# 52 dummy products at the beginning in place of 36, in a gated cross-attention and look-up-table FFN kernel

**Profile.** How to read it: one execution, slowest core, us unless ns; L and a number is a source line. 1 busy time by engine, 2 the same in 40 slices (tenths; PEclk the granted TensorE clock), 3 DMA queues, 4 the chain that set the end, 5 groups by cost and what they waited for, 6 DMA issues and landing times. The chain is left out here.

```text
span 294.2 us, 7160 instructions
## 1 busy us (share of the span) xinstructions
PE 240.5 (82%) x2646; PEld 167.3 (57%) x2646; DVE 242.9 (83%) x507; ACT 206.5 (70%) x388; POOL 153.4 (52%) x287
## 2 busy tenths in 40 slices
PE   5999416666876658797999999989999989979996
PEld 5665104344544335565666756756756755758975
DVE  3369898899398987999799899989989989996513
ACT  0423409876675666668979989988997997996333
POOL 1337555575247433786757457538528544344330
PEclk9999955775555758689999999999999999999999
DMA  7549999899999999989979999999999999987001
GB/s 246 170 174 194 182 314 256 220 237 187 225 224 188 226 232 225 188 169 192 146 162 203 209 235 176 182 255 194 243 187 181 209 201 217 221 180 145 18 2 37
DMA packets 164630, 56.27 MB, mean 191 GB/s; under 512 B 159474, under 2 KB 162676, under 8 KB 163956
## 3 DMA queue, kind: packets, MB, share of 16 engines
q1 hardware_dynamic: 162016, 53.71, 92.9%
q10 hardware_dynamic: 2580, 2.10, 2.3%
HBM read 13.85 MB, written 2.11 MB: 54 GB/s over the span
## 5 line engine op out<-in xcount | busy, mean ns | idle before, releaser
L859 DVE TENSOR_SCALAR_CACHE_REDUCE ctxT_sb<-S 128x1024 f16<-128x1024 f32 x128 | 152.6, 1218 | 17.9 <-PE S L1068 17.2
L665 ACT ACTIVATE work<-S,ebias 128x1024 uint16<-128x1024 f32 x86 | 95.5, 1113 | 29.5 <-DVE ctxT_sb L859 17.2
L1068 PE MATMUL S<-keysT,qT 64*128 64x512 f16 x256 | 55.4, 432 | 30.4 <-ACT work L665 20.7
L665 ACT ACTIVATE spread<-S,ebias 128x1024 uint16<-128x1024 f32 x42 | 46.5, 1110 | 4.0 <-DVE ctxT_sb L859 3.9
L1068 PEld LDWEIGHTS S<-keysT,qT 64*128 64x128 f16 x256 | 12.4, 94 | 50.8 <-ACT work L665 26.9
L850 DVE TENSOR_SCALAR marks<-spread,group_sb 128x1280 bf16<-128x1280 bf16 (+3 forms) x60 | 34.5, 615 | 0.8 <-PE S L1179 0.8
L539 POOL TENSOR_TENSOR vT<-vT 128x256 f32<-128x256 f32 x21 | 15.3, 727 | 37.7 <-ACT vT L700 37.7
L515 POOL TENSOR_TENSOR parts<-parts 128x160 f32<-128x160 f32 (+3 forms) x30 | 16.2, 540 | 34.2 <-ACT parts L674 34.2
L1138 PE MATMUL B<-yT,wg 128*128 128x128 f32 x144 | 25.2, 297 | 1.2 <-ACT vT L700 0.6
L1179 PE MATMUL S<-pickers,marks 128*128 128x48 bf16 (+1 forms) x536 | 23.5, 203 | 0.1
L1179 PEld LDWEIGHTS S<-pickers,marks 128*128 128x128 bf16 (+1 forms) x536 | 21.1, 110 | 3.1 <-issue 1.8
(11 more groups left out here) (173 smaller groups left out, 454.2 us busy)
## 6 DMA issues: line engine op xcount, KB each, us to landing
spread<-idx_dram SPq DMA_DIRECT2D x2, 688.0 KB
spread<-idx_dram SPq DMA_DIRECT2D x4, 344.0 KB
idx_dram<-idx SPq DMA_DIRECT2D x3, 344.0 KB, 4.2
ctxT_sb<-ctxT SPq DMA_DIRECT2D x2, 512.0 KB, 4.4
out<-x_sb SPq DMA_DIRECT2D x8, 128.0 KB, 2.1
spread<-idx_dram SPq DMA_DIRECT2D x3, 320.0 KB
x_sb<-x ACTq DMA_DIRECT2D x1, 896.0 KB, 14.0
spread<-idx_dram SPq DMA_DIRECT2D x1, 736.0 KB
```

The lines of the kernel that those rows point to most:

```text
L665: nc.scalar.activation(probs[pair_buffer(p)][:, j, :], score_buffer(u)[:, :], ACT.Exp, bias=ebias[u % 3][:, :], scale=-1.0, accum_out=psum ...
L859: nc.vector.tensor_scalar(junk[:, u % 2, :], score_buffer(u)[:, :], math.log(PMAX), None, ALU.add, ALU.min, accum_out=ebias[u % 3][:, :]). ...
L1068: last = nc.tensor.matmul(score_buffer(u)[:, c * HALF:(c + 1) * HALF], qT[t % 2][c * R:(c + 1) * R, h, :], keysT[c * R:(c + 1) * R, h, :], ...
```

**Old kernel.**

| what | before |
|---|---|
| median of 3 runs (lowest, highest) | 299.43 us (296.51, 300.27) |
| profiled execution: its time, its span | 295.92 us, 294.2 us |
| busy: TensorE matmul, weight loads | 240.5 us (82%), 167.3 us (57%) |
| busy: VectorE, ScalarE, GpSimd | 242.9 us (83%), 206.5 us (70%), 153.4 us (52%) |
| mean granted clock of TensorE | 0.877 |

**Task.**

```python
def _L0_xattn_ref(x, cond, Wq, bq, Wkv, bkv, Wp, bp):
    B, N, C = x.shape
    H, hd = (NUM_HEADS, HEAD_DIM)
    q = (x @ Wq + bq).reshape(1, B * N, H, hd)
    kv = (cond @ Wkv + bkv).reshape(1, -1, 2, H, hd)
    k, v = (kv[:, :, 0], kv[:, :, 1])
    ...
    q = _fq_sym(q, axis=-1)
    k = _fq_sym(k, axis=-1)
    v = _fq_sym(v, axis=2)
    attn = jnp.einsum('bhqd,bhkd->bhqk', q, k)
    attn = jax.nn.softmax(attn.astype(jnp.float32), axis=-1)
    attn = _fq_unsigned(attn, axis=-1)
    out = jnp.einsum('bhqk,bhkd->bhqd', attn, v)
    out = jnp.transpose(out, (0, 2, 1, 3)).reshape(B, N, C)
    return out @ Wp + bp

def _L0_ffn_ref(x, lut, gate_idx, up_idx, down_idx):
    gate = _ghost_linear(x, gate_idx, lut)      # lut[idx], then x @ w.T
    up = _ghost_linear(x, up_idx, lut)
    h = jax.nn.silu(gate) * up
    return _ghost_linear(h, down_idx, lut)

x = x + jnp.tanh(g_xattn[0]) * _L0_xattn_ref(_layernorm(x, axis=-1), ctx_2048, ...)
x = x + jnp.tanh(g_ffn[0]) * _L0_ffn_ref(_layernorm(x, axis=-1), ...)
```

**Change tried.** The count of dummy products at the beginning is raised from 36 to 52. Nothing else differs.

```diff
@@ -73,7 +73,7 @@
     ROUND = 1.5 * 2.0 ** 23
     QMAX, PMAX, SMIN = 127.0, 255.0, 1e-8
     EPS = 1e-5
-    WARM = 36
+    WARM = 52
     LAG = 6
     TOUCH = 6
 
```

**Outcome.** The edit cost 0.68% of the run time.

52 dummies make the kernel slower: 299.0 us median (297.19 to 303.09, 20 runs) against 298.08 us (294.45 to 300.27, 20 runs) of 36 dummies beside it, ratio 1.0068 with a 95% interval of 1.0035 to 1.0101, which is about 2.0 us. The ratio leaves out the runs over 1.5% above the fastest of their kernel, and the medians, which differ by 0.92 us, are of all runs. The profiled execution took 298.63 us, with a span of 296.9 us, against 295.92 and 294.2 us before.

The account below looks back on a forecast made before the run. The first scores were taken to wait for the key and query transposes, the later units to be paced by VectorE, ScalarE and transposing DMAs. The sum was 299.4 - 1.9 = 297.5 us, range 294.3 to 300.3 us.

Parts of the forecast that it names:

- 16 more dummies end inside the wait for the key weights and delay nothing: Start of TensorE: sixteen more dummies take 1.8 us, ending near 7.8, before the key weights land at 8.00 us.
- They close the gap, and the clock rises before or in the key blocks: Key blocks on TensorE: closing the 2.02 us idle gap gives full speed by the second block, 1.8 us per block.
- The first scores gain 1.5 to 2 us: First scores, at 40.08 us before: 1.5 to 2 us earlier if the clock rises early, nothing if it doesn't.
- Of this 1.9 us reach the end, 299.4 - 1.9 = 297.5 us: Whole kernel: some gain is lost among the 128 units, yet 1.9 us come off 299.4, giving 297.5 us.
- The strongest way to the other side: Units behind the earlier start: shifted against index loads and clock changes, a transpose's wait outweighs the gain; 301 us, no separate chance.

**Why the prediction was wrong.**

The transpose lands 6.57 us after its issue in place of 4.62, TensorE waits 2.83 us in place of 0.87, and units 24 to 28 take 11.08 us in place of 8.76. Those 2.3 us turned a lead of 1.2 us into a loss, in the one profiled execution of each kernel; the kernel became slower by 0.68% (2.0 us, interval 0.35 to 1.01%).

That the fetch delays this transpose is shown: of eleven traces the three with a fetch between its issue and its landing, all with 52 dummies, have it landed after 6.57, 6.29 and 6.26 us, the other eight after 4.53 to 4.71 us. In those three units 24 to 28 take 11.08, 11.23 and 11.66 us. That the count and not the dummies' time makes the kernel slower has two runs behind it. With 9 dummies of 512 columns, the time of 36 at another count, the kernel took 302.65 us, ratio 1.0163 (1.01 to 1.0226). With 36 dummies of 185 columns, the time of 52 at the count of 36, it took 298.11 us, ratio 1.001 (0.9964 to 1.0057), with a wait of 0.95 us and 9.03 us for units 24 to 28. That this one wait is what the 0.68% consist of is the likeliest reading and not shown: see what stays open.

Over ten traces (all but the one with 340 products added), of the transposes of probabilities issued behind 145 us, the 92 with a fetch starting within the 3 us after their issue landed 5.21 us after it on average, the other 318 after 4.42 us: a fetch costs the transpose that it meets 0.8 us on average. On how the fetches come about, the Trainium skill (Runtime: NRT & Kernel Launch, Instruction fetch mechanics) says that instruction memory is refilled in blocks of 16 KiB or 256 instructions, over a DMA queue that the sequencer drives itself, and that crossing a block is mostly hidden. The traces agree on the block (16,384 bytes in each packet of the profile's instruction queue). On the cost they add something: it may be hidden from TensorE's own sequencer, but it isn't from a transpose that is under way, which landed up to 2 us later.

**Step by step.**

1. *16 more dummies end inside the wait for the key weights and delay nothing.* Right: they were expected to end near 7.8 us and ended near 7.5. The key products began at 7.47 us instead of 8.00, since the weights landed earlier in that execution (7.1 us), with no idle time between.
2. *They close the gap, and the clock rises before or in the key blocks.* Right in the trace: 1.95 and 1.99 us for blocks that had taken 3.75 and 3.78. The clock rose at 7.47 us instead of 17.3, and before either rise TensorE had been busy. Wrong in that the one profiled execution was taken for the rule: with 36 dummies and the third matrix's index loads cut to 16 columns the clock rose at 6.5 us, and the first block took 1.97 us; with 9 dummies of 512 columns, as long as 36, it rose at 5.3 us. So in part of the executions of the kernel before there was nothing to gain. The Trainium skill (TensorE: Matmul & The Clock Gate, Part 1: The HAM clock gate) says that the activity monitor runs freely and does not begin anew with the kernel, so that the moment of the rise moves from run to run. The traces with 36 dummies agree that it moves: 6.5 and 17.3 us.
3. *The first scores gain 1.5 to 2 us, as the waits of the key transposes for VectorE, 2.0 us in all, go away.* The size was near, 2.3 us (40.08 to 37.74), but by luck. The waits did fall from 2.0 to 0.3 us, and the four key transposes became only 0.3 us shorter (12.19 to 11.92 us). Of the rest, 1.1 us are the queries' transpose, whose issue took 1.65 us in place of 2.73, and 0.8 us an earlier start of the key transposes (22.82 to 22.01). That start hangs on an index load and lay anywhere between 20.54 and 22.91 us in the eleven traces, 22.91 with the same 52 dummies, so it is not the change's.
4. *Of this 1.9 us reach the end, 299.4 - 1.9 = 297.5 us.* This is the step that failed. The prediction expected some of the 1.5 to 2 us to be lost among the units, and then put nearly all of it into the sum. It took the gain at the first scores for a gain at the end, in a stretch whose DMA queue had no room. The lead of 4.3 us at the first maximum was 1.2 us at unit 16: SyncE's queue is held by the loads and stores of the indices, and the value transposes, issued 4.7 us earlier, took 6.09 us in place of 2.91. With the value transposes put ahead of the second spreading load they took 2.62 us, and the kernel was still at 1.0059 (1.0007 to 1.0111): the queue's work only moves. With 36 dummies of 185 columns, which give the lead without the 32 instructions, the lead of 4.0 us was gone at unit 16 and the kernel gained nothing measurable (1.001, 0.9964 to 1.0057). By these runs the term should have been about 0 and not 1.9 us.
5. *The strongest way to the other side: a transpose's wait returns more than the start gave, 301 us.* The wait was named rightly, its cause was not. It was put down to a shifted start against index loads and clock; the wait that was found comes with a shifted fetch, a term that the sum did not have. That the clock sets the time between 40 and 125 us is not supported either: with 340 more dummies the granted clock was 0.82 there in place of 0.54, and the kernel was 2.4% slower than with 36. That run adds the work of 340 products and 680 instructions, so it doesn't exclude the clock.

**What stays open.** How much of the 0.68% is the late transpose of units 20 and 21. At unit 127 the profiled execution with 52 dummies was 1.5 us behind the kernel before, and 1.2 us more came behind it, where the clock was at half from 266.9 to 270.3 us; TensorE had waited 1.03 us just ahead, as it had in the kernel before, where the clock stayed. And the trace with 36 dummies of 185 columns, without the late transpose, was at 268.05 us at unit 127, level with the 268.12 us of 52 dummies. The intervals of the two kernels overlap, and 52 dummies timed once more gave 1.0043 (0.9986 to 1.0099), so the size of the loss is uncertain. 8 dummies and 127, whose instruction counts lie 56 and, modulo the 256 of a block, 74 below that of 36, were 3.2% and 1.9% slower than 36, but 8 dummies are also 1.6% slower than the 9 wide ones, at nearly the same count, so something of the later start or of chance is in it. Which transposes cost the time in these three kernels was read at two places only. At 171 us, with 8 dummies, a transpose met a fetch 4.2 us after its issue and landed after 6.24 us, where before it met one after 1.1 us and landed after 4.90; TensorE waited 1.80 us where it had not waited, and then the clock fell. At 244 us, with 9 wide dummies, TensorE waited 1.22 us in place of 0.46, the clock fell to 0.51 for 7 us, and six products of the FFN took 2.91 us that had taken 1.54. That transpose met a fetch in the kernel before as well (landed after 5.82 and 5.23 us), so the share of the fetch in it isn't shown.

**What to carry to other kernels.**

Where small DMAs on the critical path run back to back, count instructions as well as time: 32 instructions more at the beginning moved each later fetch of TensorE's code by an eighth of a block and went with 0.7%, and 54 fewer, at the same time of the dummies, with 1.6%. Before believing or giving up a small change, keep its count fixed: dummy work can be made wider instead of more, as with 36 dummies of 185 columns. A lead at the beginning is worth only what the queue behind it has room for; read whether that queue rests before carrying the lead to the end. And a wait that goes away is not yet time that is won: here 1.7 us less of waiting made four transposes 0.3 us shorter.

**What the runs showed of the hardware that was not expected.**

A fetch of 16 KB can hold up a transpose for longer than the fetch itself takes: in a 2 us window with such a fetch of 0.96 us the other queue moved 343 packets, against 1656 in one without, and the transpose landed 2 us later. Where in a transpose the fetch falls seems to matter: with 8 dummies one met it 4.2 us after its issue and landed after 6.24 us; before, the same transpose met it after 1.1 us and landed after 4.90. A short wait for a late transpose can cost more than itself, because the clock may fall behind it: in the kernel with 8 dummies a wait of 1.80 us at 171 us was followed by 3.4 us at half the clock (172.2 to 175.6 us), and units 60 to 64 took 2.4 us longer than before (9.55 against 7.12 us). It need not: after the same wait of 1.03 us the clock fell at 266.9 us with 52 dummies and not with 36. TensorE's clock rose at 6.5 us in one execution and at 17.3 us in another with the same 36 dummies.
